# Expert stage of a graph-attention and mixture-of-experts kernel: the routing of graphs 32 to 63, the output biases, and the loops of three engines

### What does this kernel compute?

```python
pooled = x.mean(axis=1)                              # x: layer-normed, (64, 128, 384)
logits = pooled @ router_w.T + router_b              # 4 experts
top_v, top_i = jax.lax.top_k(logits, 2)
gates_k = jax.nn.softmax(top_v, axis=-1)
h = jnp.einsum('bld,edh->belh', x, w1) + b1[None, :, None, :]      # 384 -> 768
h = jnp.stack([_ACTS[i](h[:, i]) for i in range(e)], axis=1)       # gelu, silu, mish, gelu
out = jnp.einsum('belh,ehd->beld', h, w2) + b2[None, :, None, :]   # 768 -> 384
y = jnp.einsum('be,beld->bld', gate, out) + x
return (y - mu) * jax.lax.rsqrt(var + LN_EPS) * ln_g + ln_b
```

### Which lines change?

VectorE: the steps of the second routing half come at the end of a job, behind activate_second, and are spread over (1,0), (1,1), (2,0), (2,1) and (3,0) in place of (1,0) to (2,1). The output biases stand in front of finish; those of graph 1 are added at (2,0), no longer at (2,1). The expert's number is read once for each job and kept in a register for the biases. ScalarE: the tanh of the second half's gap is done at (3,0). SyncE: the first load of xz3 stands at graph 3, no longer at graph 2. TensorE, GpSimd and SyncE run all 64 graphs (66 steps) as straight code; VectorE and ScalarE keep the loop.

```diff
+        def every_expert_step(engine, step):
+            for b in range(B + 2):
+                if b == 4:
+                    engine.wait_ge(routed, 2)
+                step(b, b % 4, b // 4)
...
 (sync)  def expert_step(b, m, lap):
+                if isinstance(b, int) and b == 3:
+                    sp.wait_ge(routed, 2)
+                    load_xz(3, 3)
                 finish(b, m)
...
-                if isinstance(b, int) and b == 2:
-                    sp.wait_ge(routed, 2)
-                    load_xz(3, 3)
...
-            expert_steps(pe, expert_step)
+            every_expert_step(pe, expert_step)
...
-            expert_steps(pool, expert_step)
+            every_expert_step(pool, expert_step)
...
 (scalar) def expert_step(b, m, lap):
-                    if isinstance(b, int) and (b, k) == (2, 1):
-                        tanh_of_gap(1)
...
+                    if isinstance(b, int) and (b, k) == (3, 0):
+                        tanh_of_gap(1)
...
 (vector) def route_second_half(b, k):
                 if (b, k) == (1, 1):
                     route_expert(1, 0)
+                if (b, k) == (2, 0):
                     route_rest()
-                if (b, k) == (2, 0):
+                if (b, k) == (2, 1):
                     route_greatest(1, 1)
                     route_expert(1, 1)
-                if (b, k) == (2, 1):
+                if (b, k) == (3, 0):
                     route_factors()
                     route_gates(1)
...
                     if graph(b, 0):
-                        e = choice(b, k)
+                        experts.append(choice(b, k))
...
-                    if k == 1 and graph(b, -2):
-                        finish(b - 2, (m - 2) % 4)
-                    if isinstance(b, int):
-                        route_second_half(b, k)
-                    if k == 1:
-                        if isinstance(b, int) and b == 1:
+                    if isinstance(b, int) and (b, k) in ((1, 1), (2, 0)):
+                        if b == 1:
                             dve.wait_ge(b2_loaded, 16)
                         for late in range(K):
-                            if isinstance(b, int) and b in (1, 2):
-                                add_output_bias(b - 1, late, b - 1, 0, choice(b - 1, late))
+                            add_output_bias(b - 1, late, b - 1, 0, choice(b - 1, late))
+                    if k == 1:
                         for late in range(K):
                             if graph(b, 0) and (not isinstance(b, int) or b > 1):
-                                add_output_bias(b, late, m, lap, choice(b, late))
+                                add_output_bias(b, late, m, lap, experts[late])
+                        if graph(b, -2):
+                            finish(b - 2, (m - 2) % 4)
                     if graph(b, 0):
-                        activate_first(b, k, e)
+                        activate_first(b, k, experts[k])
...
                     if graph(b, 0):
-                        activate_second(b, k, e)
+                        activate_second(b, k, experts[k])
                     if k == 0 and graph(b, 1) and not (isinstance(b, int) and b < 1):
                         rest_of_ut(b + 1, (m + 1) % 4, lap + (m + 1) // 4)
+                    if isinstance(b, int):
+                        route_second_half(b, k)
```

More of the change, by code:

```diff
@@ L476, in expert_step @@
                     refill(b + 1, (m + 1) % 4, lap + (m + 1) // 4)
-            expert_steps(sp, lambda b, m, lap: expert_step(b, m, lap) if graph(b, 0) else send(b - 2, (m - 2) % 4))
+            every_expert_step(sp, lambda b, m, lap: expert_step(b, m, lap) if graph(b, 0) else send(b - 2, (m - 2) % 4))
             for m in range(4):
@@ L1478, in expert_step @@
             def expert_step(b, m, lap):
+                experts = []
                 for k in range(K):
                     if graph(b, 0):
-                        e = choice(b, k)
+                        experts.append(choice(b, k))
                         if not isinstance(b, int) or b > 0:
-                            take_hidden(b, k, m, lap, e)
+                            take_hidden(b, k, m, lap, experts[k])
                     if k == 0 and graph(b, -2):
                         add_experts(b - 2, (m - 2) % 4)
-                    if k == 1 and graph(b, -2):
-                        finish(b - 2, (m - 2) % 4)
-                    if isinstance(b, int):
-                        route_second_half(b, k)
-                    if k == 1:
-                        if isinstance(b, int) and b == 1:
+                    if isinstance(b, int) and (b, k) in ((1, 1), (2, 0)):
+                        if b == 1:
                             dve.wait_ge(b2_loaded, 16)
                         for late in range(K):
-                            if isinstance(b, int) and b in (1, 2):
-                                add_output_bias(b - 1, late, b - 1, 0, choice(b - 1, late))
+                            add_output_bias(b - 1, late, b - 1, 0, choice(b - 1, late))
+                    if k == 1:
                         for late in range(K):
                             if graph(b, 0) and (not isinstance(b, int) or b > 1):
-                                add_output_bias(b, late, m, lap, choice(b, late))
+                                add_output_bias(b, late, m, lap, experts[late])
+                        if graph(b, -2):
+                            finish(b - 2, (m - 2) % 4)
                     if graph(b, 0):
-                        activate_first(b, k, e)
+                        activate_first(b, k, experts[k])
                     if k == 0 and graph(b, -1):
```

### What does the profiler show before the change?

One profiled execution on the slowest core, in us unless ns is written; L12 is line 12 of the kernel. 1 busy time (PEld: TensorE's weight loads), 2 busy tenths in 40 slices (PEclk: granted clock), 3 DMA queues, 4 the chain that ended last, 5 costly groups with the idle time before them and its releaser, 6 DMA issues.

```text
span 1627.5 us, 46196 instructions
## 1 busy us (share of the span) xinstructions
PE 1588.3 (98%) x12720; PEld 1524.6 (94%) x12721; DVE 1211.8 (74%) x3752; ACT 969.9 (60%) x2882; POOL 684.5 (42%) x1105
## 2 busy tenths in 40 slices
PE   8999999999999999979999999999999999999998
PEld 7999999999999999869999999999999999999997
DVE  5788788887888878766866666776777867677776
ACT  6899999998888988852433333443444434343442
POOL 3778888777877777631111111111111111111112
PEclk9999999999999999999999999999999999999999
DMA  6433333344444433672111111111211112111111
GB/s 187 157 116 124 114 111 120 120 159 160 150 157 154 161 118 114 225 309 84 47 58 57 58 60 60 59 60 60 61 60 45 56 59 60 60 60 60 60 45 45
DMA packets 93517, 163.94 MB, mean 101 GB/s; under 512 B 10304, under 2 KB 73792, under 8 KB 92096
## 3 DMA queue, kind: packets, MB, share of 16 engines
q1 hardware_dynamic: 91664, 145.01, 27.3%
q10 hardware_dynamic: 1584, 15.73, 2.6%
HBM read 96.22 MB, written 64.49 MB: 99 GB/s over the span
## 4 chain that ended last, share of the span: by engine, by line
PE 90%; DVE 4%; ACT 2%; issue 2%; DMA 1%; DVEq 1%; POOL 1%; ACTq 0%; POOLq 0%; SPq 0%
PE bank L488 69%; PE bank L562 5%; PE bank L697 5%; PE bank L515 3%; PE bank L585 3%; PE bank L602 2%; PE bank L571 1%; PE bank L594 1%; DVE inverse L1430 1%; ACT prob L769 1%; DVE half_t L1423 1%; DVE inverse L1426 1%; DMA xu_scratch<-xu 1%; ACT at_hi L991 0%; DVEq L1307 0%
## 5 line engine op out<-in xcount | busy, mean ns | idle before, releaser
L488 PE MATMUL bank<-w_hi,ut_in 128*128 x1536 | 421.4, 341 | 0.4
L488 PE MATMUL bank<-w_both,at_hi 128*128 x1524 | 389.8, 336 | 9.2 <-DVE at_lo L1395 9.2
L769 ACT ACTIVATE prob<-att,heads 128x128 f32<-128x128 f32 x768 | 297.9, 400 | 13.6 <-DVE heads L1159 11.7
L488 PEld LDWEIGHTS bank<-w_both,at_hi 128*128 128x128 f32 x1524 | 275.3, 188 | 14.2 <-issue 14.1
L488 PEld LDWEIGHTS bank<-w_hi,ut_in 128*128 128x128 f32 x1536 | 279.6, 188 | 1.4 <-issue 1.4
L488 PE MATMUL bank<-w_lo,ut_in 128*128 x768 | 256.9, 335 | 0.0
L488 PE MATMUL bank<-w_both,at_lo 128*128 x762 | 255.7, 336 | 0.0
L991 ACT ACTIVATE at_hi<-bank,gate_col 128x384 fp32r<-128x384 f32 x254 | 133.8, 578 | 200.0 <-PE bank L697 198.0
L913 ACT ACTIVATE hid<-hid 128x384 f32<-128x384 f32 x192 | 95.1, 527 | 254.7 <-DVE hid L1316 252.6
L1316 DVE TENSOR_TENSOR hid<-bank,b_wide 128x384 f32<-128x384 f32 x256 | 130.8, 552 | 117.9 <-PE bank L488 111.6
L1395 DVE SCALAR_TENSOR_TENSOR at_lo<-bank,gate_col,at_hi 128x384 fp32r<-128x384 f32 x254 | 144.9, 612 | 96.1 <-ACT at_hi L991 96.0
(11 more groups left out here) (140 smaller groups left out, 3506.9 us busy)
## 6 DMA issues: line engine op xcount, KB each, us to landing
xu_scratch<-xu SPq DMA_DIRECT2D x64, 384.0 KB, 2.3
xz<-xu_scratch SPq DMA_DIRECT2D x64, 384.0 KB, 3.2
x_in<-in_x SPq DMA_DIRECT2D x32, 384.0 KB, 3.4
xu<-in_x SPq DMA_DIRECT2D x32, 384.0 KB, 4.3
ut_scratch<-ut_out SPq DMA_DIRECT2D x64, 192.0 KB, 1.9
ut_in<-ut_scratch SPq DMA_DIRECT2D x64, 192.0 KB, 2.4
out_dram<-xz SPq DMA_DIRECT2D x64, 192.0 KB, 1.9
w_lo<-in_L_ffn_w SPq DMA_DIRECT2D x4, 1152.0 KB, 6.1
```

What stands on the lines that cost most here:

```text
L488: last = nc.tensor.matmul(acc, lhs[c][a], rhs[c][b], start=start and n == 0, stop=stop and n == len(terms) - 1)
L769: nc.scalar.activation(prob[g][:, hh, :], att[g][:, head, :], ACT.Exp, bias=neg_max[g][:, head:head + 1], scale=-1.0, accum_out=row_sum[g] ...
```

### How long did it take before?

| what | value |
|---|---|
| median time (3 runs) | 1630.68 us |
| lowest, highest | 1630.11, 1630.93 us |
| the profiled execution: its time | 1629.46 us |
| the profiled execution: its span | 1627.5 us |
| granted TensorE clock, mean | 0.997 of full |
| busy: TensorE, VectorE, ScalarE, GpSimd | 98%, 74%, 60%, 42% |
| share of the chain that ended last: TensorE, VectorE | 90%, 4% |
| xz<-xu_scratch, from issue to landing | 3.2 us (median) |

### What was predicted before the run?

The prediction took TensorE to bound the expert stage; 3 us at graph 2, 2 at the loop's second round and 0.3 at other waits sum to about 5.3 us, giving 1625.4 us, range 1622.5 to 1628.6.

### Faster or slower?

The kernel needs nearly the same time, 0.33% less.

| | before | after |
|---|---|---|
| median, 8 runs each | 1630.97 us | 1625.56 us |
| lowest to highest | 1630.11 to 1631.57 | 1624.92 to 1626.81 |
| ratio, 95% interval | | 0.9967 (0.9957 to 0.9978) |
| profiled execution: time, span | 1629.46, 1627.5 us | 1624.92, 1623.0 us |
| busy TensorE, VectorE | 1588.3, 1211.8 us | 1587.8, 1193.3 us |

The kernel is 5.4 us faster; by the interval, 3.6 to 7.0 us.

A forecast was written before the change was run, and what follows sets the result against it.

The forecast's parts named there:

- TensorE bounds the stage: Expert stage: a job's 36 matmuls take 6.25 us and jobs follow closely, so only places where TensorE stands still give time.
- At graph 2: Largest at_lo wait, 2.4 us, plus slow clock: moving factors, gates and two biases gives up to 4.2 us, 3 us kept.
- the clock's part: Behind the graph 2 wait: the next 18 matmuls take 4.98 us, where half a job takes 3.1, another 1.8 us.
- The 1 us of cost: Graph 3: xz3's load, issued late, takes about 3.2 us; VectorE's biases wait for it before at_lo; 1 us taken off.
- The loop's end: Between jobs at 1153.14 and 1162.73: straight code removes TensorE's 2.5 us wait; VectorE and ScalarE still pause; 2 us counted.
- The other waits: Remaining at_lo waits, at mish jobs where ScalarE's high part is late: earlier biases and fewer register reads give 0.3 us.

### Why was the prediction right?

The prediction was 1625.4 us and the median is 1625.56 us. The main cause of the gain is the place of the routing: in the kernel before, VectorE did the last steps of the routing of graphs 32 to 63 in front of the low part at_lo at graph 2, and TensorE stood for 2.4 us. With only the routing spread, and all four output biases still in front of at_lo, that job went from 11.14 to 6.90 us, 4.24 of the 5.65 us that the two traces differ from graph 1 to the end. About 1.5 of the 4.24 us is the lower clock behind the wait, which was not there each time; the median with only the routing spread was 1627.12 us beside 1630.02 us, with an interval from 0.8 us slower to 5.4 us faster.

- *TensorE bounds the stage, only its standing times can give anything.* Right. VectorE's busy time fell by 18.5 us (1211.8 to 1193.3), and the kernel gained 5.4 us, at the places where TensorE had waited.
- *At graph 2 up to 4.2 us, less 1 us for the later load of xz3: 3 us.* The 4.2 us were right in the trace, with a limit: the kernel before with only its loops on TensorE, GpSimd and SyncE taken away waited 2.45 us at the same place, kept its full clock and lost 2.7 us, not 4.2 (so the clock's part was 1.5 us, where the prediction had 1.8). Moving two of the biases as well, which the prediction counted in, was not needed; moved alone they left 2.1 us of the loss. The 1 us of cost was mis-sized. The load ended late and VectorE did wait for it, as the prediction said, but 1.60 us, and TensorE 0: VectorE's at_lo was made from 768.70 us on, in time for the job. The term measured 4.24 us, not 3.

VectorE's timeline in the kernel after, at graph 3:

```profile
766.78 0.62 DVE L1413 SCALAR_TENSOR_TENSOR xz<-b_wide,gate_col,xz 128x384 f32<-128x384 f32 x1 [1.60 <-DMA xz<-xu_scratch]
...
768.70 1.14 DVE L1402 SCALAR_TENSOR_TENSOR at_lo<-bank,gate_col,at_hi 128x384 fp32r<-128x384 f32 x2
```

- *The loop's end: 2 us, after what the pauses of VectorE and ScalarE give back.* Right in its direction, but the size was 1.5 us and the reason only half of it: three jobs there took 23.41 us before, 21.91 after, and three undisturbed ones take 20.70. TensorE's own 2.5 us pause is gone. Two jobs of 7.49 and 7.52 us follow, 1.21 us over. Of these, 0.63 us came from the loops that VectorE (which paused 3.41 us) and ScalarE kept: with these two straight as well, the three jobs took 21.28 us. The other 0.58 us has nothing to do with a loop: with none on any engine, the first of the jobs still took 7.48 us, as it lies right behind a job whose expert uses mish, and two later jobs in such a place took 7.33 and 7.34 us. The prediction didn't have this wait; in the kernel before, TensorE's pause covered it, and this job took 6.96 us. With loops on all engines the place took 23.05 to 24.92 us in four kernels, the longest with a lowered clock, so this term is uncertain by about a microsecond either way.
- *The other waits: 0.3 us.* Here the step failed, in two parts that cancel. Five jobs next to one whose expert uses mish became 1.56 us shorter together and five others 1.73 us longer. No run has the order of biases and finish alone, but the shorter ones follow it: they stayed short with the three loops put back (7.24 to 7.79 us) and with the expert's number read again (7.33 to 7.76 us), and stayed long in the kernel before with only the routing spread (7.66 to 8.10 us). Before, finish started GpSimd's addition in xz, and VectorE's second bias ran at the same time and took up to 1.06 us in place of 0.62; after, its mean is 0.614 us where it was 0.818:

```profile
L1406 DVE SCALAR_TENSOR_TENSOR xz<-b_wide,gate_col,xz x128: 606/620/1057, 738.5 to 1612.2; 128x384 f32<-128x384 f32 x128
```

```profile
L1413 DVE SCALAR_TENSOR_TENSOR xz<-b_wide,gate_col,xz x128: 607/617/620, 738.3 to 1607.4; 128x384 f32<-128x384 f32 x128
```

These two rows give the least, the median and the greatest duration in ns, before and after. The Trainium skill ("SBUF — State Buffer", Who interferes with whom) says that a VectorE instruction with two SBUF inputs contends with a GpSimd instruction that reads SBUF; the traces agree: the bias has two SBUF inputs, and the long ones lie beside GpSimd's addition (one bias started at 1020.29 us and took 1.04 us, the addition ran from 1019.86 us for 1.06 us).

The longer ones come from keeping the expert's number in a register: with the number read again for the biases, and nothing else changed, the five jobs were 7.06 to 7.10 us and the trace 1.70 us shorter than that of the changed kernel (its median was 1621.82 us, beside 1630.02 us of before; the medians alone don't tell it from the changed kernel). That the missing reads bring VectorE 0.45 us of idle time in front of the next hidden tile is shown; why they do is open. It takes the loop too: with all engines straight and the number still in a register, these jobs took 6.90 us. Two more jobs of this kind stayed at 7.07 and 7.11 us in the changed kernel.

That the total came within 0.2 us is luck, as the terms erred to opposite sides: 1.2 us too little at graph 2, 0.5 us too much at the loop's end, and 0.5 us too much for the rest (0.2 us lost where 0.3 us gained was forecast), in the traces.

### What carries over to other kernels?

Where one engine runs in an even beat, look at the few places where the beat breaks, and move the helper engine's side work behind the operation that the bound engine waits for: about 2.8 us of routing, the idle time behind it included, stood in front of at_lo and cost 2.7 us, or 4.2 with the lower clock, and behind it cost nothing. A second piece of work moved to an earlier place needs room there, or the wait moves with it (two biases moved one job earlier still left 2.1 us of loss). Taking the loop from the bound engine (here with GpSimd and SyncE) and not from its helpers gives only part of what the place loses, here 1.5 of 2.7 us: 0.6 us stayed with the helpers' loops, and 0.6 us was another wait that the pause had covered. Before a pause is counted as a gain, see what else waits under it.

### What did the runs show of the hardware that was not expected?

- The end of a loop round costs much more than a branch: TensorE stood 2.09 to 2.67 us there in the four kernels in which it has a loop, VectorE 3.20 to 4.60 us in seven, with no releaser in the profile. The Trainium skill ("Advanced Engine Details and Errata", Control Flow Timing) puts an unconditional branch at about 51 ns; the measured pauses are some forty to ninety times that, so the branch alone is not what they are, and no run here tells what the rest is.
- A wait of TensorE of 2.4 us was followed by 18 matmuls at the lower clock (4.98 us, granted 0.50) in one kernel, and at the full clock (3.39 us, granted 1.00) in another, with 2.45 us of waiting. At the loop's end a pause of 2.35 us was followed by the lower clock (36 matmuls in 7.33 us, where 6.25 is usual), and pauses of 2.09, 2.48 and 2.67 us in three other kernels were not. So the clock fell behind two of six such pauses, and their length doesn't tell them apart.
- Fewer instructions made VectorE later: without two reads of the expert's number for each graph, it was idle 0.45 us at a place where it had not been idle before, five times in the stage, as long as VectorE ran the loop.
